# Expert gate and up products of a two-layer mixture-of-experts kernel, computed transposed, with the weights as the stationary operand

## The edit

Gate and up are computed transposed: a chunk of 128 columns of the expert's weights is the stationary operand and the transposed tile the moving one, so that hidden values come out with their own index on the partitions, as down wants them. The transposes of the hidden values, their PSUM bank and ScalarE's copy of them are gone, and a tile takes one step fewer. Layer 0's 352 hidden values are worked on as 384 (zeros behind them). Gate and up weights are no longer kept in SBUF: for each tile the sync engine reads the tile's expert number and loads that expert's gate and up (two DMAs) into one of four buffers. Down weights of both layers are loaded once. The plan `STEPS` stays. The addition of the value biases on GpSimd (`biased`) is the same in both kernels.

```diff
@@ memory
-        expert_mem = sb("expert_mem", [P, max(sum(n for k, n in BIG.items() if k.endswith(l)) for l in "01")])
+        n_row, n_tile = 2 * GT * P // 2, GT * 2 * EXPERT_TILES // 2
+        expert_mem = sb("expert_mem", [P, BIG["wd0"] + max(BIG["wd1"], n_row + 2 * n_tile)])
+        weights_mem = sb("weights_mem", [P, W_BUFS, 2, BANK])
...
-        act_g, hid = sb("act_g", [P, 2, BANK]), sb("hid", [P, 2, BANK])
-        sh_act, sh_h = (act_g, rope[:, 0, 0:2]), (hid, rope[:, 0, 2:4])
-        hidT = sb("hidT", [P, 2, BANK])
+        act_g, hidT = sb("act_g", [P, 2, BANK]), sb("hidT", [P, 2, BANK])
...
-            return (2 * u, 2 * u + 1, 4 + u, 7 - u) if alone else (4, 5, 6, 7)
+            return (2 * u, 2 * u + 1, 6 + u, 4 + u) if alone else (4, 5, 6, 7)
@@ the DMA-issuing engine (sync)
-            for k in BIG:
-                if not k.endswith("1"):
-                    sp.dma_start(big_sb[k][:, :], big[k]).then_inc(big_loaded[0], 16)
+            for k in ("sg", "su", "sd", "wd0"):
+                sp.dma_start(big_sb[k][:, :], big[k]).then_inc(big_loaded[0], 16)
...
-            store_rows(0, 0)
-            store_rows(0, 1)
-            results(0, 0)
-            store_rows(1, 0)
-            sp.wait_ge(proj_done, PIECES)
-            results(0, 1)
-            sp.wait_ge(down_ready, 2 * EXPERT_TILES)
-            for k in BIG:
-                if k.endswith("1"):
-                    sp.dma_start(big_sb[k], big[k]).then_inc(big_loaded[1], 16)
-            sp.wait_ge(proj_done, PIECES * GROUPS)
...
+            def tile_weights(l, g, t):
+                before, u, ffn = tiles_before(l, g), t % W_BUFS, (FFN0, FFN1)[l]
+                last = before + t - W_BUFS if t >= W_BUFS else before - EXPERT_TILES + max(range(t, EXPERT_TILES, W_BUFS))
+                at_least(sp, up_ready, last + 1)
+                e = sp.value_load(expert_of[0:1, before + t:before + t + 1], min_val=0, max_val=EXPERTS - 1)
+                for m, k in enumerate((f"wg{l}", f"wu{l}")):
+                    sp.dma_start(weights_mem[:, u, m, 0:ffn], big[k].rearrange("p (e n) -> p e n", e=EXPERTS)[:, bass.ds(e, 1), :].rearrange("p o n -> p (o n)")
+                                 ).then_inc(weights_loaded[u], 16)
+            def first_weights(l, g):
+                sp.wait_ge(expert_ready, GROUPS * l + g + 1)
+                for t in range(W_BUFS):
+                    tile_weights(l, g, t)
+            def step(l, g, s):
+                if s >= 1 and s + W_BUFS - 1 < EXPERT_TILES:
+                    tile_weights(l, g, s + W_BUFS - 1)
...
+            def layer1_attention(g, tiles):
+                if g == 0:
+                    sp.wait_ge(tables_ready, 2 * GROUPS)
+                    sp.dma_start(big_sb["wd1"], big["wd1"]).then_inc(big_loaded[1], 16)
+                else:
+                    sp.wait_ge(proj_done, PIECES)
+                results(0, g)
+                tiles("start", "sum0", "sum1", "sum2", "sum3", "ln0", "ln1")
+                tiles(*ATTENTION1)
...
+            for attention, g, l, beside in SECTIONS:
+                tiles = Steps(routing, step, l, beside)
+                if attention == 0:
+                    layer0_attention(tiles)
+                else:
+                    layer1_attention(g, tiles)
+                for k in range(ROUTING_STEPS[attention]):
+                    if attention == 1 and g == 1 and k == 7:
+                        sp.wait_ge(proj_done, PIECES * GROUPS)
+                    routing(attention, g, k)
+                    tiles(f"routing{k}")
+                tiles.next(max(0, EXPERT_TILES - W_BUFS + 1 - tiles.s))
+                first_weights(*divmod(GROUPS * l + beside + 1, GROUPS))
@@ gpsimd
+            nc.gpsimd.memset(weights_mem[:, :, :, FFN0:padded(FFN0)], 0.0).then_inc(pads_zeroed, 1)
@@ TensorE step
                 def result():
-                    t = c - 2
-                    e = expert(n - 2) if alone else experts.pop(n - 2)
-                    pe.wait_ge(hidT_done, n - 1)
+                    t = c - 1
+                    e = expert(n - 1) if alone else experts.pop(n - 1)
+                    pe.wait_ge(hid_done, n)
                     for j, (a, size) in enumerate(down):
                         mm = nc.tensor.matmul(bank(tile_banks(alone, t % 2)[3], DIM, 2 * DIM), hidT[0:size, t % 2, j * P:(j + 1) * P],
                                               w_down[l][0:size, bass.ds(e, 1), j, :].rearrange("p o d -> p (o d)"),
                                               start=(j == 0), stop=(j == len(down) - 1))
                     mm.then_inc(down_ready, 1)
-                def product(m, w, signal):
-                    nc.tensor.matmul(bank(tile_banks(alone, c % 2)[m], 0, ffn), tile_xT[:, c % 2, :],
-                                     w[l][:, bass.ds(e, 1), :].rearrange("p o n -> p (o n)"), start=True, stop=True).then_inc(signal, 1)
+                def product(m, signal):
+                    for j in range(len(down)):
+                        mm = nc.tensor.matmul(bank(tile_banks(alone, c % 2)[m], j * P, (j + 1) * P),
+                                              weights_mem[:, c % W_BUFS, m, j * P:(j + 1) * P], tile_xT[:, c % 2, :], start=True, stop=True)
+                    mm.then_inc(signal, 1)
                 if c == -1:
-                    pe.wait_ge(big_loaded[l], 16 * (6 if l == 0 else 3))
+                    pe.wait_ge(big_loaded[l], 16 * (4 if l == 0 else 1))
+                    if l == 0:
+                        pe.wait_ge(pads_zeroed, 1)
+                        pe.wait_ge(sh_added, GTOK // SH_TOKENS)
                     pe.wait_ge(expert_ready, GROUPS * l + g + 1)
                     if alone:
                         pe.wait_ge(tileT_done, before)
-                        pe.wait_ge(down_done, before - 2)
                     else:
                         at_least(pe, down_done, before)
-                        experts[n + 1] = expert(n + 1)
                     tile_transposed()
                     return
                 if c < EXPERT_TILES:
-                    e = expert(n) if alone else experts[n]
+                    u = c % W_BUFS
+                    pe.wait_ge(weights_loaded[u], 32 * (weights_before(l, g, u) + i + c // W_BUFS + 1))
                     pe.wait_ge(tileT_done, n + 1)
                     if alone:
-                        at_least(pe, gate_done, n + 1 - lag)
+                        at_least(pe, gate_done, n - 1)
                     elif c > 0:
-                        pe.wait_ge(gated, tiles_before(l, g) + c)
-                    product(0, w_gate, gate_ready)
+                        pe.wait_ge(gated, n)
+                    product(0, gate_ready)
                     if not alone and c + 1 < EXPERT_TILES:
-                        if c >= 1:
-                            at_least(pe, down_done, n - 2)
                         tile_transposed()
-                    at_least(pe, hid_done, n + 1 - lag)
-                    product(1, w_up, up_ready)
-                    if not alone and c + 1 < EXPERT_TILES:
-                        experts[n + 1] = expert(n + 1)
-                if 1 <= c <= EXPERT_TILES:
-                    pe.wait_ge(hid_done, n)
-                    at_least(pe, hidT_done, n - lag)
-                    for j, (a, size) in enumerate(down):
-                        mm = nc.tensor.transpose(PS[0:size, tile_banks(alone, (c - 1) % 2)[2], j * P:(j + 1) * P],
-                                                 hid[:, (c - 1) % 2, a:a + size], ident)
-                    mm.then_inc(hidT_ready, 1)
-                if c >= 2:
-                    at_least(pe, down_done, n - 2)
-                if alone and c + 1 < EXPERT_TILES:
-                    if c < 2:
-                        pe.wait_ge((hidT_done, down_done)[c], before)
-                    tile_transposed()
-                if c >= 2:
-                    if not alone and c + 1 < EXPERT_TILES:
-                        pe.wait_ge(tileT_done, n + 2)
-                    elif (l, g) == (1, 0) and c == EXPERT_TILES:
-                        pe.wait_ge(tileT_done, n + 1)
+                    at_least(pe, hid_done, n - 1 if alone else n)
+                    product(1, up_ready)
+                    if not alone:
+                        experts[n] = expert(n)
+                    elif c + 1 < EXPERT_TILES:
+                        if c == 0:
+                            pe.wait_ge(down_done, before)
+                        elif c == 1:
+                            pe.wait_ge(gated, before)
+                        tile_transposed()
+                if c >= 1:
+                    if alone:
+                        at_least(pe, down_done, n - 2)
+                    else:
+                        at_least(pe, down_done, n - 1)
                     result()
@@ ScalarE step
-                last_chunk = chunks(ffn)[-1][1]
-                whole = len(chunks(ffn)) * P - (P if last_chunk < P else 0)
```

(102 more changed lines are left out.)

## The computation

```python
# layer 0 (hidden size I = 352), layer 1 (hidden size F = 512)
g = jnp.einsum('th,ehi->tei', x, Wg)
u = jnp.einsum('th,ehi->tei', x, Wu)
d = jnp.einsum('tei,eih->teh', jax.nn.silu(g) * u, Wd)
expert_out = jnp.einsum('te,teh->th', combine, d)
...
for e in range(E):
    h = jax.nn.silu(x @ w1[e].T) * (x @ w3[e].T)
    out = out + wte[:, e:e + 1] * (h @ w2[e].T)
```

## Baseline

| what | before |
|---|---|
| time, median of 3 | 977.69 us |
| profiled execution, its own time | 979.88 us |
| profiled execution, span | 977.9 us |
| TensorE busy | 831.0 us (85%) |
| TensorE weight loads busy | 599.4 us (61%) |
| VectorE busy | 590.9 us (60%) |
| ScalarE busy | 383.6 us (39%) |
| GpSimd busy | 406.9 us (42%) |
| mean granted TensorE clock | 0.951 |
| DMA, mean | 53 GB/s |
| chain that ended last | TensorE 63%, VectorE 21%, DMA 5%, ScalarE 4% |

### One profiled run, no edit

One profiled execution on the slowest core, in us unless ns is written; L12 is line 12 of the kernel. 1 busy time (PEld: TensorE's weight loads), 2 busy tenths in 40 slices (PEclk: granted clock), 3 DMA queues, 4 the chain that ended last, 5 costly groups with the idle time before them and its releaser, 6 DMA issues.

```text
span 977.9 us, 15480 instructions
## 1 busy us (share of the span) xinstructions
PE 831.0 (85%) x4666; PEld 599.4 (61%) x4667; DVE 590.9 (60%) x1637; ACT 383.6 (39%) x959; POOL 406.9 (42%) x406
## 2 busy tenths in 40 slices
PE   5999977998998799789698774697999998999990
PEld 2676755775776667566576553565765665666660
DVE  4556648754544755557836768778568575633333
ACT  2324422224544354345344543353345444333331
POOL 2111120104435453464633843544247455566642
PEclk9999998999999999989999997798999999999995
DMA  9100010000002111400000135500001211611114
GB/s 345 58 1 1 1 44 1 12 3 20 23 22 76 31 40 26 113 28 14 28 20 28 36 71 152 220 17 20 17 27 35 73 39 36 165 40 43 40 32 134
DMA packets 45458, 52.12 MB, mean 53 GB/s; under 512 B 5968, under 2 KB 39120, under 8 KB 44496
## 3 DMA queue, kind: packets, MB, share of 16 engines
q1 hardware_dynamic: 35408, 30.80, 9.8%
q0 software_dynamic: 9984, 20.47, 8.0%
HBM read 34.73 MB, written 16.52 MB: 52 GB/s over the span
## 4 chain that ended last, share of the span: by engine, by line
PE 63%; DVE 21%; DMA 5%; ACT 4%; issue 4%; POOL 2%; SPq 1%; DVEq 0%; POOLq 0%
PE PS L736 18%; PE PS L730 9%; PE PS L858 5%; PE PS L834 5%; PE PS L771 4%; PE PS L805 3%; PE PS L847 3%; PE PS L871 3%; DVE act_g L1409 2%; PE PS L906 2%; DMA tile_x<-rows,token_at 2%; DMA normedT<-home 2%; PE PS L723 1%; DVE stats L1424 1%; PE PS L915 1%
## 5 line engine op out<-in xcount | busy, mean ns | idle before, releaser
L736 PE MATMUL PS<-expert_mem,tile_xT 128*128 x624 | 277.8, 547 | 24.4 <-DVE act_g L1409 21.8
L599 POOL DMA_INDIRECT home<-tile_y,home_at x156 | 156.8, 1005 | 275.2 <-ACT tile_y L1144 220.2
L579 POOL DMA_INDIRECT tile_x<-rows,token_at x156 | 155.9, 999 | 125.1 <-DVE home_at L1583 58.2
L730 PE MATMUL PS<-expert_mem,hidT 128*128 x1092 | 153.9, 281 | 6.5 <-issue 4.0
L736 PEld LDWEIGHTS PS<-expert_mem,tile_xT 128*128 128x128 f32 x624 | 100.5, 194 | 72.2 <-issue 70.4
L730 PEld LDWEIGHTS PS<-expert_mem,hidT 128*128 128x128 f32 x1092 | 135.6, 193 | 13.6 <-issue 9.6
L1144 ACT ACTIVATE hidT<-PS 128x256 f32<-128x256 f32 (+1 forms) x234 | 89.0, 415 | 94.5 <-PE PS L771 94.4
L1409 DVE SCALAR_TENSOR_TENSOR act_g<-act_g,PS 128x352 f32<-128x352 f32 (+1 forms) x117 | 67.0, 572 | 89.0 <-ACT act_g L1159 88.6
L771 PEld LDWEIGHTS PS<-con_sb,hid 128*128 128x128 f32 x546 | 67.1, 141 | 69.7 <-issue 63.9
L1159 ACT ACTIVATE act_g<-PS 128x352 f32<-128x352 f32 (+1 forms) x117 | 59.3, 506 | 122.7 <-PE PS L736 122.5
L771 PE MATMUL PS<-con_sb,hid 128*128 128x128 f32 x546 | 87.7, 278 | 1.6 <-DVE hid L1412 0.9
(11 more groups left out here) (242 smaller groups left out, 1187.9 us busy)
## 6 DMA issues: line engine op xcount, KB each, us to landing
rows<-routed SPq DMA_DIRECT2D x4, 1024.0 KB, 5.6
normedT<-home SPq DMA_DIRECT2D x16, 256.0 KB, 3.9
routed<-home SPq DMA_DIRECT2D x16, 256.0 KB, 5.6
tile_x<-rows,token_at POOLq DMA_INDIRECT x156, 2.6
home<-tile_y,home_at POOLq DMA_INDIRECT x156, 2.3
X<-in_x SPq DMA_DIRECT2D x4, 512.0 KB, 7.9
expert_mem<-in_wg SPq DMA_DIRECT2D x1, 2048.0 KB, 9.5
expert_mem<-in_wu SPq DMA_DIRECT2D x1, 2048.0 KB, 13.3
```

The costliest lines, as they stand in the source:

```text
L579: pool.indirect_dma_start(tile_x[:, t % X_BUFS, :], None, rows[l][g], bass.IndirectOffsetOnAxis(ap=token_at[:, n % 2, t:t + 1], axis=0)).t ...
L599: pool.indirect_dma_start(home[l][g], bass.IndirectOffsetOnAxis(ap=home_at[:, n % 2, t:t + 1], axis=0), tile_y[:, t % Y_BUFS, :], None).th ...
L730: mm = nc.tensor.matmul(bank(tile_banks(alone, t % 2)[3], DIM, 2 * DIM), hidT[0:size, t % 2, j * P:(j + 1) * P], w_down[l][0:size, bass.ds ...
L736: nc.tensor.matmul(bank(tile_banks(alone, c % 2)[m], 0, ffn), tile_xT[:, c % 2, :], w[l][:, bass.ds(e, 1), :].rearrange("p o n -> p (o n)" ...
```

## Timing with the edit

Change in run time: -1.4%.

The changed kernel takes 964.62 us against 976.54 us, a ratio of 0.9857 with a 95% interval of 0.981 to 0.9903: faster by 1.4%, where 4% were forecast, and above the forecast range. The profiled execution takes 965.51 us (span 963.7). TensorE's busy time fell by 41.0 us (831.0 to 790.0), the span by 14.2 us.

A forecast was written before the change was run, and what follows sets the result against it. TensorE was taken to bound the stretches that the change touches. The sum was 977.7 - 17 (tiles alone) - 22 (beside attention) - 3 (drains less weight loads) = 936 us; the prediction was 938 us, between 918 and 962.

The forecast's parts named there:

- The price of a tile: Tiles alone at the end: layer 1 gate and up 1.78 us for 1.81, transposes' 0.44 us gone; 17 us over 39 tiles.
- Four buffers, some 8 us ahead when alone, speak against it: Expert tiles' weight loads: buffers' lead of some 8 us argues against streamed weights coming late.
- the strongest way to the other side: Streamed weights late behind the sync engine's other waits: 0.5 us on each of 156 tiles, 78 us, giving 1014 us.
- I count two thirds of those 33 us, 22: Tiles beside attention: TensorE saves 16 us in layer 0 and 17 in layer 1; two thirds, 22 us, reaches the end.
- A step less per tile takes some 2 us off each of four drains: Drains of the tile pipeline: one step fewer per tile saves some 2 us at each of four, 8 us.
- Some 5 that I allow for weight loads standing ahead of the result loads: Changes of group: weight loads ahead of result loads cost some 5 us, leaving 3 us of the drains' 8.

## Afterwards

### Why the direction was right and the size wrong

The forecast was 938 us (918 to 962), the kernel took 964.6, from 976.5. Faster was right; some 40 of 978 us were promised (42 by the forecast's own sum) and 12 came.

**The price of a tile: right.** The forecast priced the short float32 instructions of gate and up like those of down, 0.111 us each, and so a tile of layer 1 alone at near 2.8 us for 3.25; it measured 2.79. Layer 0's padded product was put at 0.67 us and measured 0.67. With the weight stream left out, the last group's stretch took 148.7 us instead of 169.0, a gain of 20.3 for the 19 forecast.

**"Four buffers, some 8 us ahead when alone, speak against it": wrong, and the larger miss.** The forecast named the late stream as the strongest way to the other side and gave it no price in the sum, but for 5 us at the changes of group. With the stream left out the kernel took 950.4 us, so it costs 14 us (12 by the ratios to the kernel before), 10.9 of them in the last group. There the loads of four tiles, the last scatter and the result loads of the group before came together, and the fifth tile's weights were issued behind all of them: TensorE stood still for 7.24 us with the DMA engines 98% busy, and then ran at a granted clock of 0.50. The buffers' lead was worked out from the steady pace, where it does hold (tiles come every 2.79 us at 80% DMA share and 243 GB/s), not from the change of group, where they are all filled at once. Issuing the loads in another order gave little back: with the weights issued ahead of and between the result loads the kernel took 961.5 us, a ratio of 0.9852 for 0.9857; with the loads moved behind the result loads at the first two group changes 962.5; with both 959.2. In the first of these the wait for weights had become one for result loads: VectorE stood still for 2.98 us until they landed, before it copied the rows that the fifth tile's gate needs, and TensorE stood for 3.13 us behind it. With half the bytes and the same order the kernel took 955.6 us, but this wait stayed (1.80 us on VectorE at the sixth tile). How the rest of the price divides into bytes and places in the queue stays open.

**"I count two thirds of those 33 us, 22": wrong.** The 33 us were what TensorE was to be spared beside attention. With no stream at all, everything up to the last group gained 10.5 us, and 4.8 with it. Adding 42 us of TensorE work back beside attention, with no stream, cost 10.0 us there and restored the time before the change, 808.4 us for 808.9. So about a quarter of TensorE's work beside attention reaches the end. Two things took the rest. The granted clock fell with the work: between the kernel with the work put back and the same without it, TensorE's busy time differs by 24.5 us only, at a mean granted clock of 0.96 and 0.94. And of these 24.5 us 14.5 became waiting: the waits for VectorE's act_g grew from 25.7 to 34.5 us (from 21.8 before the change to 33.2 in the changed kernel). The forecast had seen that chain, and had sized it by what it cost before instead of by what the shorter TensorE work would uncover.

**"A step less per tile takes some 2 us off each of four drains": wrong for the three beside attention.** With the transposes' work put back on TensorE and nothing else, everything up to the last group took 808.4 us for 808.9, so the shorter pipeline and ScalarE's saved copies together show 0.5 us, or some 3 if one counts that the padded products were still in it; the forecast had 6 for these three drains.

**"Some 5 that I allow for weight loads standing ahead of the result loads" at the changes of group: the effect is there, its price is not.** The last scatter of a group landed after 8.04 us for 2.24 at the first change. But issuing the loads behind the result loads gained nothing that stands clear of the noise (962.5 us for 964.6), a gather landing after 7.01 us in its place, and without the stream the stretch around the first change was hardly shorter (153.1 for 154.0 us). At the second change the altered order took 2.8 us off a stretch of 55.7 us, and part of that was made good behind it anyway. All that the stream cost up to the last group was 5.7 us in single executions, near the 5 allowed, but for the most part not shown to be from this cause.

The main causes of 12 us instead of 40, as measured: the weight stream, 14 us for the 5 allowed; and the share of the work beside attention that reaches the end, a quarter instead of two thirds. Without the stream everything up to the last group gained 10.5 us where 28 were forecast (22 of TensorE's work, 6 of drains), so 17.5 are missing there. In the profiled executions this adds up: of the sum's 42 us, 17.5 are missing up to the last group, the stream took 5.7 for 5 there and 10.9 for nothing in the last group, which otherwise gained 20.3 for 19, and 14.2 are left.

### What to carry to other kernels

Where an engine works in the gaps of another stage, price a saving on it by the share that reaches the end, and measure that share by putting the work in twice or back in; a busy share of 85% does not say it, and here it was a quarter of the work at full clock. When resident data are to be streamed instead, price the worst stretch and not the mean: the one where all buffers are filled at once and other transfers are due. A landing time that grew is no cost until a kernel without it is faster. And when a wait has moved, read the engine that feeds the waiting one: a gap without a named releaser was here VectorE, standing for result loads ahead of the copy that TensorE needed.

### What was not expected of the hardware

Less work on TensorE made it slower per instruction: up to the last group the mean granted clock was 0.94 without the extra transposes and 0.96 with them, and 42 us of work at full clock showed as 24.5 us of busy time. After a stop of 7.24 us in the last group the clock was at 0.50, and 16 instructions took 3.78 us where they take 1.95. The length of the stop alone does not say it: with the last group's order altered they took 2.02 us behind a stop of 3.13, and with half the bytes besides 3.35 behind one of 2.09. Loads on the sync engine's queue made a scatter of GpSimd's queue land after 8.04 us for 2.24 (with the loads issued behind it, the result loads that wait for it could be issued after 2.4), and a gather after 7.01 us for a median of 2.6 before the change.
